# A convolution behind a group norm on 8 cores: the second channel half's group sums go from VectorE to TensorE, and the work up to there is put in another order

## The chip, the cores and the metric

The kernel runs on 8 cores of one Trainium2 chip. Each core computes one image of the batch of 8; the cores share nothing but the memory bandwidth. The metric is the device time of the slowest core in microseconds (us). Below, PE is TensorE (matmul), PEld its weight loads, DVE is VectorE, ACT is ScalarE, POOL is GpSimd and SP the queue that issues the DMAs.

## The reference

```python
# x: (8, 256, 80, 80) f32; W0: (256, 256, 3, 3); lora_A: (8, 256*9); lora_B: (256, 8)
def _gn(v, G=32, eps=1e-5):            # group norm over 8 channels x 80 x 80
    g = v.reshape(B_, G, C_ // G, H_, W_)
    m = jnp.mean(g, axis=(2, 3, 4), keepdims=True)
    s = jnp.var(g, axis=(2, 3, 4), keepdims=True)
    return ((g - m) / jnp.sqrt(s + eps)).reshape(v.shape)
base_out = _conv(v, W0)                # 3x3, stride 1, pad 1
low = _conv(v, A_kern)                 # lora_A as a 3x3 filter with 8 outputs
delta = einsum('or,brhw->bohw', lora_B, low)
out = x + base_out + 2.0 * delta       # with v = _gn(x)
```

## The kernel before, in words

The 256 channels lie as two halves c = 0 and 1 of 128 partitions. In the rows, xs is the image, w_full the filter with the low-rank part merged into it, u the rounded input of the products, ps the PSUM.

The convolution is a Winograd transform along the image's height: six "points" are made from rows of the centred image (DVE: `start_transform` into `common`, `end_transform` into `t_rows`), each is multiplied by its own filter, and the products are added into the output. Numbers are split in two f16 parts, hi and lo: ACT rounds the hi part of u (`round_first_hi`, `round_hi`), DVE subtracts to get the lo part (`round_lo`), and PE runs three passes, hi by hi, hi weights by lo input, lo weights (`lo_w`) by hi input. The points are done in six stages of two points (`UNITS`); a stage has four products (k, co): two points by two output halves. Each product has three taps and, per pass and input half ci, two groups g of 400 columns, each group in a PSUM bank of its own.

Stage 0 is the one that waits for the norm, so it runs ci outermost: all 72 matmuls of half 0 (36 of group 0, 36 of group 1), then the 72 of half 1. Every engine runs its instructions in the order in which they are written here; semaphores join them. For each half c the front does this:

- ACT (`take_stats`) and DVE (`take_pieces`, 400 columns each) take mean and variance records; DVE merges them (BN_AGGR into `turn_in`), and the values of the 8 channels of a group are summed across partitions.
- From the sums DVE makes `neg_mean`, then the squared deviation `dev_in`; it is summed over the group too, and gives `var`.
- ACT takes the root (`take_root`); DVE makes `row_scale` from it in four small steps that depend on one another (`take_scale`).
- ACT and DVE centre the rows in place (`centre`, adding `neg_mean`); DVE transforms; ACT rounds the first hi part, which needs `row_scale`, and PE starts that half's products (`hi_first`).

For half 0 the sum over a group is a matmul of PE with a 128x128 block matrix of ones (`group_ones`, line 970). For half 1 it is DVE's `group_sums`: transpose, reduce, copy, transpose, each waiting for the one before. Ahead of half 0's products PE also runs 12 matmuls on zeros (line 975, `warm`), ahead of everything 16 (line 943).

A DVE instruction that is passed to `take_first_moments` or `take_scale` as `between` is put where the engine would otherwise wait. In the order of before, the part of ACT that matters reads:

```python
            centre(1, 0, 0)
            centre(0, 1, 3)
            take_root(1)
            centre(0, 1, 1)

            act.wait_ge(scale_ready, 2)
            round_first_hi(1)
```

where `centre(half, c, part)` takes 1680 columns for (1, 0, 0), 800 for (0, 1, 3), 1600 for (0, 1, 1).

## Time and profile before

| | |
|---|---|
| time, median of 3 runs | 188.75 us (188.58 to 188.89) |
| the profiled execution's own time | 188.69 us |
| span of its slowest core, core 3 | 186.9 us |
| spans of the 8 cores | 185.3 to 186.9 us |
| PE busy | 169.5 us, 91% of the span |
| DVE busy | 166.5 us, 89% |
| ACT busy | 83.0 us, 44% |

The span runs from the first to the last instruction of a core; 1.8 us of the execution's time lie around it. Busy shares are means over the whole span, so the stage in which an engine waits has to be looked up by itself.

### The profile page before, as it was taken

How to read it: one execution, taken by the hardware profiler on the slowest of the kernel's cores; microseconds unless marked ns; L12 is line 12 of the kernel's file. 1: busy time of each engine (PE TensorE's matmuls, PEld its weight loads, DVE VectorE, ACT ScalarE, POOL GpSimd, SP SyncE). 2: the span in 40 equal slices, each digit the busy share in tenths (PEclk: the TensorE clock that was granted, in tenths of full speed). 3: DMA queues.
4: the chain of work that ended last, by engine and by line, in shares of the span. 5: the costliest groups of instructions: out<-in, count | busy, mean ns of one | idle time of the engine just before them, and what ended most of it. 6: DMA issues, size and time to landing. Idle time of an engine off the chain costs nothing.

```text
span 186.9 us, 2353 instructions; the slowest of 8 cores (185.3 to 186.9 us)
## 1 busy us (share of the span) xinstructions
PE 169.5 (91%) x936; PEld 96.4 (52%) x936; DVE 166.5 (89%) x204; ACT 83.0 (44%) x90; POOL 3.5 (2%) x43
## 2 busy tenths in 40 slices
PE   7855917999999999999999999999999999999980
PEld 4312314455555555555555555555555555555570
DVE  3063998899999999999999999999999999999982
ACT  3838887797769564634374080014550111000000
POOL 5000001000000000000000000000000000000000
PEclk9955555699999999999999999999999999999999
DMA  3999998000000000000000000000000000664727
GB/s 74 274 293 330 325 350 290 10 0 0 2 0 0 4 0 0 0 4 0 0 0 4 0 0 2 0 4 0 0 0 0 4 0 0 260 263 182 307 107 288
DMA packets 2938, 15.76 MB, mean 84 GB/s; under 512 B 344, under 2 KB 352, under 8 KB 2528
## 3 DMA queue, kind: packets, MB, share of 16 engines
q1 hardware_dynamic: 2928, 15.62, 24.0%
q8 instruction: 7, 0.11, 0.2%
q14 instruction: 3, 0.02, 0.0%
HBM read 9.07 MB, written 6.55 MB: 84 GB/s over the span
## 4 chain that ended last, share of the span: by engine, by line
PE 72%; DVE 15%; DMA 5%; issue 2%; ACT 2%; SPq 1%; POOL 0%; DVEq 0%; POOLq 0%
PE ps L986 70%; DMA w_full<-w0t_dram 5%; DVE stats L585 4%; DVE xs L935 2%; DVE common L738 1%; DVE t_rows L754 1%; ACT w_lo L414 1%; DVE w_full L556 1%; PE ps L960 1%; DVE w_lo L710 1%; DVE xs L682 1%; ACT u L460 1%; DVE u L774 1%; SPq L307 0%; PE ps L970 0%
## 5 line engine op out<-in xcount | busy, mean ns | idle before, releaser
L986 PE MATMUL ps<-u,w_hi 128*128 128x395 f16 (+3 forms) x588 | 104.7, 333 | 1.5 <-ACT u L460 1.5
L986 PEld LDWEIGHTS ps<-u,w_hi 128*128 128x128 f16 x588 | 57.5, 99 | 44.2 <-issue 3.4
L986 PE MATMUL ps<-u,w_lo 128*128 128x395 f16 (+3 forms) x294 | 53.9, 329 | 0.0
L986 PEld LDWEIGHTS ps<-u,w_lo 128*128 128x128 f16 x294 | 28.6, 98 | 20.2
L472 ACT ACTIVATE prod<-ps,bias,evac_scale 128x800 f32<-128x800 f32 x16 | 15.5, 1013 | 28.1 <-PE ps L986 15.1
L450 ACT ACTIVATE u<-t_rows,row_scale 128x1600 f16<-128x1600 f32 (+1 forms) x12 | 18.2, 1516 | 13.2 <-DVE t_rows L764 9.6
L774 DVE SCALAR_TENSOR_TENSOR u<-t_rows,row_scale,u 128x1600 f16<-128x1600 f32 (+1 forms) x14 | 22.7, 1642 | 1.2 <-ACT u L460 0.7
L738 DVE SCALAR_TENSOR_TENSOR common<-xs 128x1600 f32<-128x1600 f32 (+2 forms) x16 | 22.5, 1403 | 0.0
L556 DVE SCALAR_TENSOR_TENSOR w_full<-ps,w_full 128x512 f32<-128x512 f32 (+1 forms) x10 | 6.0, 632 | 9.9 <-ACT w_lo L414 8.9
L960 PE MATMUL ps<-common 16*128 16x512 f32 (+1 forms) x20 | 12.9, 811 | 0.7 <-DMA common<-lora_dram 0.7
L804 DVE SCALAR_TENSOR_TENSOR xs<-prod,xs 128x800 f32<-128x800 f32 x12 | 11.2, 984 | 0.0
L470 ACT ACTIVATE prod<-ps,evac_scale 128x800 f32<-128x800 f32 x4 | 3.7, 928 | 16.3 <-PE ps L986 16.3
L836 DVE TENSOR_TENSOR xs<-prod,xs 128x1600 f32<-128x1600 f32 x6 | 10.8, 1822 | 0.1
L427 ACT ACTIVATE xs<-xs,neg_mean 128x1600 f32<-128x1600 f32 (+2 forms) x7 | 10.7, 1539 | 0.1
L935 DVE SCALAR_TENSOR_TENSOR xs<-ps,evac_scale,xs 128x400 f32<-128x400 f32 (+2 forms) x20 | 9.3, 542 | 0.6 <-PE ps L986 0.6
L960 PEld LDWEIGHTS ps<-common 16*128 16x128 f32 (+1 forms) x20 | 5.1, 262 | 6.8 <-issue 5.4
L761 DVE SCALAR_TENSOR_TENSOR t_rows<-common 128x800 f32<-128x800 f32 x8 | 7.9, 993 | 0.3
L585 DVE BATCH_NORM_STATS2 stats<-xs 128x6 f32<-128x400 f32 x16 | 8.1, 562 | 0.0
L436 ACT ACTIVATE w_hi<-w_full,w_scale 128x768 f16<-128x768 f32 x8 | 7.2, 924 | 1.8 <-DVE w_full L576 1.7
L754 DVE SCALAR_TENSOR_TENSOR t_rows<-xs,common 128x400 f32<-128x400 f32 (+2 forms) x8 | 7.9, 987 | 0.1
L925 DVE SCALAR_TENSOR_TENSOR xs<-ps,evac_scale,xs 128x800 f32<-128x800 f32 x8 | 7.8, 1045 | 0.1
L764 DVE SCALAR_TENSOR_TENSOR t_rows<-common 128x800 f32<-128x800 f32 x8 | 7.9, 985 | 0.0
(93 smaller groups left out, 99.7 us busy)
## 6 DMA issues: line engine op xcount, KB each, us to landing
xs<-x_dram SPq DMA_DIRECT2D x6, 800.0 KB, 17.8
out_dram<-xs SPq DMA_DIRECT2D x3, 1600.0 KB, 5.7
xs<-x_dram SPq DMA_DIRECT2D x4, 400.0 KB, 19.7
w_full<-w0t_dram SPq DMA_DIRECT2D x2, 768.0 KB, 7.8
out_dram<-xs SPq DMA_DIRECT2D x1, 800.0 KB, 3.6
w_full<-w0t_dram SPq DMA_DIRECT2D x2, 384.0 KB, 8.8
out_dram<-xs SPq DMA_DIRECT2D x1, 480.0 KB, 3.6
out_dram<-xs SPq DMA_DIRECT2D x1, 320.0 KB, 3.1
```

The source lines that it names most:

```text
L427: nc.scalar.activation(rows, rows, ACT.Identity, bias=neg_mean[:, c:c + 1]).then_inc(act_centred, 1)
L450: nc.scalar.activation(flat(u[:, s % 2, c, 0, tiles_of(g)]), flat(t_rows[:, c, tiles_of(g)]), ACT.Identity, scale=row_scale[:, c:c + 1]).t ...
L472: nc.scalar.activation(dst, src, ACT.Identity, scale=evac_scale[:, j:j + 1], bias=bias[:, SHARE_OF[j], co:co + 1]).then_inc(prod_ready, 1)
L585: nc.vector.bn_stats(stats[:, c, at:at + 2, :].rearrange("p n k -> p (n k)"), quarter(c, q)[:, piece * PIECE:(piece + 1) * PIECE]).then_in ...
L738: nc.vector.scalar_tensor_tensor(out=both_points(common[:, c, tiles], k), in0=two_rows(half, c, near, tiles, k), scalar=scalar, in1=two_ro ...
L754: nc.vector.scalar_tensor_tensor(out=both_points(t_rows[:, c, tiles], k), in0=two_rows(half, c, 0, tiles, k), scalar=A2 * B2, in1=both_poi ...
L774: nc.vector.scalar_tensor_tensor(out=flat(u[:, s % 2, c, 1, tiles_of(g)]), in0=flat(t_rows[:, c, tiles_of(g)]), scalar=row_scale[:, c:c + ...
L804: nc.vector.scalar_tensor_tensor(out=y, in0=plane(part[:, co, :]), scalar=scalar, in1=y, op0=ALU.mult, op1=ALU.add).then_inc(y_done, 1)
L836: nc.vector.tensor_tensor(y, part.rearrange("p c (t w) -> p c t w", w=W), y, ALU.add).then_inc(y_done, 1)
L935: nc.vector.scalar_tensor_tensor(out=y, in0=src, scalar=evac_scale[:, at + row:at + row + 1], in1=y, op0=ALU.mult, op1=ALU.add).then_inc(y ...
L960: nc.tensor.matmul(ps[:, n % 8, 0:cols], lora[0:rows, at:at + P], lora_bb[0:rows, 0:cols], start=True, stop=True).then_inc(delta_ready, 1)
L986: return nc.tensor.matmul(plane(ps[:, bank_of(k, co) + bank, 0:(t1 - t0) * W])[:, :, o0:o1], w[:, ci, UNITS[s][1][k], kw, co * P:(co + 1) ...
```

## The change

- **Half 1's group sums** are made by PE too. `group_sums` and `take_first_moments` go; `take_moments(c, ...)` does both halves. The two small matmuls of half 1 stand amid PE's products of half 0, group 1, in a bank that product (1, 1), group 1, uses: so that product's 9 matmuls are kept back until `var` has been made, and come just ahead of half 1's.
- **DVE's order** for half 1: BN_AGGR, then `round_lo(0, 0, 1)`, then `neg_mean` to `dev_in`, then `begin_first` (centre and the first transform), then `var`. The scale steps of half 1 have nothing between them any more.
- **ACT's order** for half 1: `centre(1, 0, 0)` goes from ahead of `centre(0, 1, 3)` to behind `take_root(1)`.
- **DVE's front**: merge 6 goes ahead of `take_w_scale`, `lo_w(1)` ahead of the last statistics, and `lo_w(2)`, in two halves, into the two waits for half 0's sums (it stood at about 49.9 us). PE's norm matmul goes behind two more of the merge products.
- **Zeros**: 28 matmuls ahead of half 0's sums, and 14 behind them where there were 12.

```diff
-WARM_BANK, WARM_PRODUCTS, WARM_COLS = 3, 12, 256
+LATE_SUMS_BANK, LATE_SUMS_COL = 1, 400
+WARM_BANK, WARM_PRODUCTS, WARM_COLS = 3, (28, 14), 256
...
@@ ACT @@
-            centre(1, 0, 0)
             centre(0, 1, 3)
             take_root(1)
+            centre(1, 0, 0)
             centre(0, 1, 1)
...
@@ DVE @@
-            def group_sums(rows, sums):
...
-            def take_first_moments(*between):
...
+            def take_moments(c, *between):
+                dve.wait_ge(rec_ready, len(ACT_QUARTERS) * (c + 1))
+                dve.wait_ge(pieces_ready, sum(len(pieces) for pieces in DVE_PIECES[:c + 1]))
+                at = slice(c, c + 1)
+                sums = (ps[:, LATE_SUMS_BANK, LATE_SUMS_COL:LATE_SUMS_COL + 3] if c else
+                        ps[:, NORM_BANK, NORM_COL:NORM_COL + 3])
+                if c:
+                    dve.wait_ge(sums_ready, 2)
+                nc.vector.bn_aggr(turn_in[:, 0:2], stats[:, c, 0:RECORDS[c]].rearrange("p n k -> p (n k)")
                                   ).then_inc(sums_wanted, 1)
                 between[0]()
-                dve.wait_ge(sums_ready, 1)
+                dve.wait_ge(sums_ready, 2 * c + 1)
...
                 between[1]()
-                dve.wait_ge(sums_ready, 2)
+                dve.wait_ge(sums_ready, 2 * c + 2)
...
                     if c == 1:
-                        dve.wait_ge(act_centred, 3)
+                        dve.wait_ge(act_centred, 2)
...
+            merge(6)
             take_w_scale()
-            merge(6)
+            merge(7)
             lo_w(0)
-            merge(7)
-            take_pieces(0, range(2))
             merge(8)
-            take_pieces(0, range(2, PIECES))
             merge(9)
+            take_pieces(0, range(PIECES))
+            lo_w(1)
             take_pieces(0, range(PIECES, len(DVE_PIECES[0])))
-            take_first_moments(lambda: lo_w(1), lambda: None)
+            take_moments(0, lambda: lo_w(2, slice(0, TAP_COLS // 2)), lambda: lo_w(2, slice(TAP_COLS // 2, TAP_COLS)))
...
-            round_lo(0, 0, 1)
-            take_moments(1)
-            take_scale(1, lambda: centre(0, 1, 2), lambda: start_transform(0, 1, 0, 0),
-                       lambda: end_transform(0, 1, 0, 0))
+            def begin_first():
+                centre(0, 1, 2)
+                start_transform(0, 1, 0, 0)
+                end_transform(0, 1, 0, 0)
+            take_moments(1, lambda: round_lo(0, 0, 1), begin_first)
+            take_scale(1, lambda: None, lambda: None, lambda: None)
...
-            for n in range(2, FOLDED):
-                lo_w(n)
+            lo_w(3)
...
@@ PE @@
-                if n == MERGES + 1:
+                if n == 8:
...
+            for _ in range(WARM_PRODUCTS[0]):
+                nc.tensor.matmul(ps[:, WARM_BANK, 0:WARM_COLS], warm[:, 0:P], warm[:, P:], start=True, stop=True)
...
+            for w, hl in ((w_hi, 0), (w_hi, 1), (w_lo, 0)):
+                first_products(0, 0, w, hl, PRODUCTS)
+            first_products(0, 1, w_hi, 0, PRODUCTS[:3])
+            group_sum(3, turn_in[:, 0:2], LATE_SUMS_BANK, LATE_SUMS_COL)
+            first_products(0, 1, w_hi, 1, PRODUCTS[:3])
+            group_sum(4, dev_in[:, 0:1], LATE_SUMS_BANK, LATE_SUMS_COL + 2)
+            first_products(0, 1, w_lo, 0, PRODUCTS[:3])
+            pe.wait_ge(var_ready, 2)
+            for w, hl in ((w_hi, 0), (w_hi, 1), (w_lo, 0)):
+                first_products(0, 1, w, hl, PRODUCTS[3:])
+            for g in range(NG):
+                for w, hl in ((w_hi, 0), (w_hi, 1), (w_lo, 0)):
+                    first_products(1, g, w, hl, PRODUCTS)
```

`first_products` is the loop body of before, for the products that it is given; `group_sum` waits for `sums_wanted` and issues one matmul of `group_ones`.

How the instructions stand, in two places. First **ACT around the root of half 1**: xs<-xs,neg_mean are the centres, std<-var the root, u<-t_rows,row_scale the first hi parts of half 1. Before:

```order
L501 ACTIVATE evac_scale<-evac_table,w_power 128x14
L427 ACTIVATE xs<-xs,neg_mean 128x1680 [waits halo_ready,mean_ready]
L427 ACTIVATE xs<-xs,neg_mean 128x800 [waits halo_ready,mean_ready]
L420 ACTIVATE std<-var 128x1 [waits var_ready]
L427 ACTIVATE xs<-xs,neg_mean 128x1600 [waits halo_ready,mean_ready]
L460 ACTIVATE u<-t_rows,row_scale 128x5x80 [waits t_first,scale_ready]
L460 ACTIVATE u<-t_rows,row_scale 128x5x80 [waits t_ready]
```

and in the changed kernel:

```order
L497 ACTIVATE evac_scale<-evac_table,w_power 128x14
L423 ACTIVATE xs<-xs,neg_mean 128x800 [waits halo_ready,mean_ready]
L416 ACTIVATE std<-var 128x1 [waits var_ready]
L423 ACTIVATE xs<-xs,neg_mean 128x1680 [waits halo_ready,mean_ready]
L423 ACTIVATE xs<-xs,neg_mean 128x1600 [waits halo_ready,mean_ready]
L456 ACTIVATE u<-t_rows,row_scale 128x5x80 [waits t_first,scale_ready]
L456 ACTIVATE u<-t_rows,row_scale 128x5x80 [waits t_ready]
```

The 1680-column centre has moved from two places ahead of the root to the place behind it; between the root and the first hi part there are now two centres where there was one.

Second **DVE around the moments of half 1**: turn_in is the aggregate, u<-t_rows,row_scale,u is `round_lo(0, 0, 1)`. Before:

```order
L774 SCALAR_TENSOR_TENSOR u<-t_rows,row_scale,u 128x800 [waits hi_ready]
L644 BN_AGGR turn_in<-stats 128x2 [waits pieces_ready,rec_ready]
L591 STREAM_TRANSPOSE turned<-turn_in 128x32 [waits stat_step]
L593 TENSOR_REDUCE grouped<-turned 128x4 [waits stat_step]
L596 COPY spread<-grouped 128x32 [waits stat_step]
L599 STREAM_TRANSPOSE turn_out<-spread 128x32 [waits stat_step]
L646 TENSOR_SCALAR neg_mean<-turn_out 128x1 [waits stat_step]
L648 TENSOR_SCALAR var_part<-turn_out 128x1
L651 TENSOR_TENSOR deviation<-turn_in,neg_mean 128x1 [waits mean_ready]
L653 TENSOR_TENSOR dev_in<-deviation 128x1 [waits stat_step]
```

and in the changed kernel:

```order
L607 BN_AGGR turn_in<-stats 128x2 [waits sums_ready,pieces_ready,rec_ready]
L743 SCALAR_TENSOR_TENSOR u<-t_rows,row_scale,u 128x800 [waits hi_ready]
L611 TENSOR_SCALAR neg_mean<-ps 128x1 [waits sums_ready]
L613 TENSOR_SCALAR var_part<-ps 128x1
L616 TENSOR_TENSOR deviation<-turn_in,neg_mean 128x1 [waits mean_ready]
L618 TENSOR_TENSOR dev_in<-deviation 128x1 [waits stat_step]
L649 TENSOR_SCALAR xs<-xs,neg_mean 128x880 [waits mean_ready]
L707 SCALAR_TENSOR_TENSOR common<-xs 128x5x80 [waits act_centred,dve_centred]
L723 SCALAR_TENSOR_TENSOR t_rows<-xs,common 128x5x80 [waits base_first]
L622 TENSOR_SCALAR var<-ps,var_part 128x1 [waits sums_ready]
L631 RECIPROCAL root<-std 128x1 [waits std_ready]
```

The four steps of the group sum behind `turn_in` are gone (and four more behind `dev_in`), `round_lo` stands behind the aggregate, and `var` comes behind the centre and the first transform, which stood behind it before.

## Rows read from the trace of the kernel before

**Rows 1.** Spans of two cores, with their mean granted TensorE clock.

```profile
core 2: 186.8 us, clock 0.932
core 3: 186.9 us, clock 0.925
```

**Rows 2.** Chain that ended last, core 3: start us, us, what.

```profile
49.15 129.30 PE ps L986 x762
```

**Rows 3.** PE in order of time, core 3: start, duration us, [idle before <-releaser].

```profile
26.88 0.56 PE L970 MATMUL ps<-turn_in,group_ones 128*128 128x2 f32 x2 [3.79 <-DVE turn_in L620]
...
28.56 2.72 PE L975 MATMUL ps<-warm 128*128 128x256 f16 x12
32.42 5.95 PE L986 MATMUL ps<-u,w_hi 128*128 128x400 f16 x24 [1.15 <-ACT u L460]
...
46.84 4.52 PE L986 MATMUL ps<-u,w_hi 128*128 128x400 f16 x24 [0.33 <-ACT u L460]
```

**Rows 4.** PE in order of time, core 2.

```profile
32.50 4.23 PE L986 MATMUL ps<-u,w_hi 128*128 128x400 f16 x24 [1.15 <-ACT u L460]
...
46.91 1.19 PE L986 MATMUL ps<-u,w_hi 128*128 128x400 f16 x6 [1.48 <-ACT u L460]
```

**Rows 5.** One stretch of core 3: busy times by engine, then PEclk, DMA share, GB/s.

```profile
34.00:35.00 1.00, 1.00 (x4) 0.45 (x3) 1.00 (x3) 1.00 (x2) 0.00 (x0) 0.50 0.00 0
```

**Rows 6.** ACT in order of time, core 3, around half 1's root.

```profile
40.78 2.71 ACT L427 ACTIVATE xs<-xs,neg_mean 128x1680 f32<-128x1680 f32 x2
44.08 0.20 ACT L420 ACTIVATE std<-var 128x1 f32<-128x1 f32 x1 [0.60 <-DVE var L655]
44.19 1.61 ACT L427 ACTIVATE xs<-xs,neg_mean 128x1600 f32<-128x1600 f32 x1
46.15 0.63 ACT L460 ACTIVATE u<-t_rows,row_scale 128x400 f16<-128x400 f32 x1 [0.35 <-DVE row_scale L675]
...
47.79 1.61 ACT L427 ACTIVATE xs<-xs,neg_mean 128x1600 f32<-128x1600 f32 x1
```

**Rows 7.** ACT's centres by shape: xcount | busy us, mean ns | idle before.

```profile
L427 ACT ACTIVATE xs<-xs,neg_mean 128x1600 f32<-128x1600 f32 x4 | 6.4, 1612 | 0.0
...
L427 ACT ACTIVATE xs<-xs,neg_mean 128x1680 f32<-128x1680 f32 x2 | 3.4, 1680 | 0.0
```

**Rows 8.** DVE in order of time, core 3, from half 1's last statistics on.

```profile
40.03 1.03 DVE L774 SCALAR_TENSOR_TENSOR u<-t_rows,row_scale,u 128x800 f16<-128x800 f32 x1
40.98 0.39 DVE L644 BATCH_NORM_AGGREGATE turn_in<-stats 128x2 f32<-128x54 f32 x1
...
42.33 0.15 DVE L646 TENSOR_SCALAR neg_mean<-turn_out 128x1 f32<-128x1 f32 x1
...
42.71 0.16 DVE L653 TENSOR_TENSOR dev_in<-deviation 128x1 f32<-128x1 f32 x1
...
43.97 0.67 DVE L682 TENSOR_SCALAR xs<-xs,neg_mean 128x880 f32<-128x880 f32 x1
...
46.04 0.58 DVE L738 SCALAR_TENSOR_TENSOR common<-xs 128x400 f32<-128x400 f32 x1
46.65 0.57 DVE L754 SCALAR_TENSOR_TENSOR t_rows<-xs,common 128x400 f32<-128x400 f32 x1
```

**Rows 9.** DVE in order of time, core 3, the front.

```profile
18.93 0.69 DVE L556 SCALAR_TENSOR_TENSOR w_full<-ps,w_full 128x512 f32<-128x512 f32 x1 [0.82 <-PE ps L960]
...
26.65 0.95 DVE L710 SCALAR_TENSOR_TENSOR w_lo<-w_full,w_scale,w_hi 128x768 f16<-128x768 f32 x1
27.52 0.15 DVE L624 TENSOR_SCALAR neg_mean<-ps 128x1 f32<-128x1 f32 x1
...
28.73 0.22 DVE L635 TENSOR_SCALAR var<-ps,var_part 128x1 f32<-128x1 f32 x1 [0.68 <-PE ps L970]
```

**Rows 10.** ACT in order of time, core 3: half 0's filter part 2.

```profile
25.66 0.92 ACT L436 ACTIVATE w_hi<-w_full,w_scale 128x768 f16<-128x768 f32 x1
```

**Rows 11.** DVE in order of time, core 2: half 0's aggregate.

```profile
26.40 0.40 DVE L620 BATCH_NORM_AGGREGATE turn_in<-stats 128x2 f32<-128x54 f32 x1 [0.41 <-ACT u L402]
```

More of the change, by code:

```diff
@@ L167, in build @@
         dev_in = sb("dev_in", [P, 32], F32)
-        dev_out = sb("dev_out", [P, 32], F32)
         ps = ctx.enter_context(nc.psum_tensor("ps", [P, 8, 512], F32))
@@ L627, in take_first_moments @@
                                                    ALU.max, ALU.add))
-                dve.wait_ge(mean_ready, 1)
+                dve.wait_ge(mean_ready, c + 1)
                 small_step(nc.vector.tensor_tensor(deviation[:, at], turn_in[:, 0:1], neg_mean[:, at], ALU.add))
@@ L705, in take_w_scale, with lo_w @@
                                         ).then_inc(w_scale_ready, 1)
-            def lo_w(n):
+            def lo_w(n, part=slice(0, TAP_COLS)):
                 dve.wait_ge(whi_ready, n + 1)
-                nc.vector.scalar_tensor_tensor(out=w_part(w_lo, n), in0=g_tile(n), scalar=w_scale[:],
-                                               in1=w_part(w_hi, n), op0=ALU.mult, op1=ALU.subtract
-                                               ).then_inc(wlo_ready, 1)
+                ins = nc.vector.scalar_tensor_tensor(out=w_part(w_lo, n)[:, part], in0=g_tile(n)[:, part],
+                                                     scalar=w_scale[:], in1=w_part(w_hi, n)[:, part], op0=ALU.mult,
+                                                     op1=ALU.subtract)
+                if part.stop == TAP_COLS:
+                    ins.then_inc(wlo_ready, 1)
             def lo_w_pair(s):
@@ L971, in _ @@
                                  start=True, stop=True).then_inc(sums_ready, 1)
-            pe.wait_ge(merged, WARM_BANK + 1)
-            for _ in range(WARM_PRODUCTS):
+            for _ in range(WARM_PRODUCTS[1]):
                 nc.tensor.matmul(ps[:, WARM_BANK, 0:WARM_COLS], warm[:, 0:P], warm[:, P:], start=True, stop=True)
@@ new lines, in group_sum, with first_products @@
+            def group_sum(n, rows, bank, col):
+                pe.wait_ge(sums_wanted, n)
+                nc.tensor.matmul(ps[:, bank, col:col + rows.shape[1]], group_ones[:], rows,
+                                 start=True, stop=True).then_inc(sums_ready, 1)
+            def first_products(ci, g, w, hl, products):
+                for k, co in products:
+                    if w is w_lo:
+                        if g + co == 0:
+                            pe.wait_ge(wlo_ready, 2 * ci + k + 1)
+                    elif g + hl + k + co == 0:
+                        pe.wait_ge(hi_first, ci + 1)
+                    elif (k, co) == ((1, 0) if g + hl == 0 else (0, 0)):
+                        pe.wait_ge(lo_ready if hl else hi_ready, done(0, ci, g))
+                    if w is w_hi and g + hl + co == 0:
+                        pe.wait_ge(whi_ready, 2 * ci + k + 1)
+                    for kw in TAP_ORDER:
+                        mm = product(0, k, co, GROUPS[g], kw, w, hl, ci,
+                                     ci + hl == 0 and w is w_hi and kw == 1,
+                                     ci == NC - 1 and w is w_lo and kw == 2)
+                    if ci == NC - 1 and g == NG - 1 and w is w_lo:
+                        mm.then_inc(pe_done, 1)
```

56 lines of the change are left out of this document (1 added, 55 removed).

## The prediction, made before the changed kernel had run

> **What bounds the kernel now.** I read the spans of the cores first: core 3 is the slowest and the profiled one, core 2 is 0.1 us shorter and serves as a second witness [rows 1]. The chain that ended last comes next: from 49.15 us on it is one piece of 762 matmuls of PE, 129.30 us long, 0.17 us each [rows 2]. Up to there PE in order of time shows one last wait, 0.33 us, which ends at 46.84 when half 1's first product starts [rows 3]. From that start to the end of the span core 3 takes 186.9 - 46.84 = 140.1 us, and core 2, which starts at 46.91 behind a wait of 1.48 us, takes 186.8 - 46.91 = 139.9 us [rows 1, 3, 4]. So the time is the start of half 1's first product plus 140 us, and what the front does counts only as far as it moves that start.
>
> TensorE's clock is not what sets it. Core 3's granted clock stands at 0.50, the 1.2 GHz level, at 34 us [rows 5], and its first 24 products take 5.95 us; on core 2 the same 24 take 4.23 us [rows 3, 4]. Core 2 is 1.7 us ahead by that and hands it all back as waits; its half 1 starts 0.07 us later than core 3's. The start is set by DVE and ACT: half 1's first rounding on ACT waits 0.35 us for `row_scale`, runs from 46.15 for 0.63 us, and PE starts 0.06 us behind it [rows 3, 6].
>
> **The change, step by step, on core 3.** I call n the start of half 1's `neg_mean` (42.33 before) and R the start of half 1's root (44.08 before).
>
> *The group sums leave DVE.* Before, `round_lo(0, 0, 1)` starts at 40.03, the aggregate at 40.98, `neg_mean` at 42.33 [rows 8]. Neighbours on DVE overlap by 0.08 us (40.03 + 1.03 is 41.06, the next starts at 40.98). After, the aggregate starts at 40.03, `round_lo` 0.31 later, and `neg_mean` is free to start 0.95 after that: n = 41.3. The sum has to come from PE by then: the aggregate ends at 40.42, and a sum of PE takes 0.56 us [rows 3], so 41.0 if PE has arrived. PE has 45 products ahead of it. At 0.17 us they take 7.65 us from the first product at 32.42, thus 40.1: just in time. **n moves by -1.03 us.**
>
> *From n to R.* Before, 44.08 - 42.33 = 1.75 us [rows 6, 8]. After, `dev_in` starts at n + 0.38 as before and the centre 0.08 behind it; it is 0.67 us long and the transform waits for its end, n + 1.16 with 0.03 for the hand-over. (The 800 columns on ACT, which the transform also awaits, now follow `neg_mean` directly; ACT ended them 1.16 us after n before, 40.78 + 2.71 [rows 6], so no later.) The transform's two steps go at 0.61 and 0.49 (46.04 to 46.65, and 0.57 less the overlap) [rows 8]; `var` takes 0.22 [rows 9], the hand-over to ACT 0.03. PE's second sum stands behind nine products, 1.53 us, and its own 0.56, so n + 2.1, in time. R = n + 0.46 + 0.70 + 0.04 + 0.61 + 0.49 + 0.22 + 0.03 = n + 2.55. **That is +0.80 us**: `var` waits behind the centre and the transform, which cover the sum but are longer than it.
>
> *From R to the product.* Before, 46.84 - 44.08 = 2.76 us: the root, one centre of 1600 columns, a wait of 0.35, the rounding [rows 6]. After, the 1680-column centre lies in between too: 0.11 to the next start after the root, then 1.68 - 0.09, 1.61 - 0.09 [rows 7] (neighbours on ACT overlap by 0.09: 44.08 + 0.20 is 44.28 and the next starts at 44.19 [rows 6]), 0.63 for the rounding, 0.06 to PE: 3.91 us. **That is +1.15 us.** `row_scale` would have been there early: root 0.20, then four dependent steps of 0.19 (two of them lie between 42.33 and 42.71 [rows 8]), so R + 1.0. Before, the 1680 columns ran from 40.78 in time that ACT had to spare; now ACT stands idle from n + 1.16 to R and does them while PE waits. ACT does not bring the rounding forward: at 46.15 it sat idle ahead of it although the next centre, at 47.79, needed nothing but the long-made mean of half 0 [rows 6].
>
> The Trainium skill's page "PSUM — Partial Sum Buffer", section "Engine vs sequencer instructions", says that the queues of ScalarE and VectorE are strict first in, first out. By that rule both centres are paid in full; could the rounding overtake them, the gate would open at R + 1.8 and PE's own work would decide. This case's rows say the same as the rule (0.35 us idle in front of ready work).
>
> *PE behind n.* Nine products, the second sum, nine more, then the nine kept back: 27 x 0.17 + 0.56 = n + 5.15, against the gate at n + 2.55 + 3.91 = n + 6.46. So the two sums and the kept-back product cost nothing: a wait of 1.3 us covers them. Without that wait they would cost 1.1 us. Such a wait didn't slow what follows on core 2 (1.48 us, then 139.9 us to the end).
>
> *The rest of the path.* The lo part of half 1 follows the second rounding (0.63 us, 0.54 behind the first) and 1.05 us of DVE, R + 5.5; PE asks for it 12 products in, R + 5.95. `lo_w(2)` no longer stands behind it on DVE (0.95 us), so DVE is ahead from there on and no new wait arises; being ahead gains nothing either, since PE has no waits there [rows 2].
>
> *The front.* How much earlier do half 0's products start? Above, the idle 0.82 us goes and `lo_w(1)`, 0.95, comes in [rows 9], close to even. The floor is ACT: `lo_w(2)`'s first half stands ahead of `neg_mean` and needs ACT's rounding of that filter, which ends at 25.66 + 0.92 = 26.58 [rows 10]; half of 0.95 behind it is 27.06, against 27.52 [rows 9]: at best 0.45 us. On core 2 ACT's statistics already held DVE, 0.41 us idle [rows 11], and nothing is gained. The second half of `lo_w(2)` lies in the 0.68 us wait [rows 9]. From below 0, from above 0.45; the slowest core counts and is the one least likely to gain, so **-0.2 us**. The zeros: 28 of them at 2.72 / 12 = 0.23 us [rows 3] are 6.4 us, in a stretch where PE had nothing to do; the 14 instead of 12 close the gap ahead of the products, 1.15 us before, by about 0.45 and make it likelier that the clock is up at the first product. That is worth nothing beyond PE's being in time for the sum.
>
> **Sum**: -1.03 + 0.80 + 1.15 - 0.20 = +0.72 us. On the profiled execution's 188.69 (span and 1.8 us around it) that is 189.4; the median of the runs, 188.75, stands 0.06 above it, which I leave in the range. With the bounds of the front (0 and 0.45) it is 189.15 to 189.6.
>
> **The rivals.**
>
> 1. *PE too late for the sum.* If the clock is still at 1.2 GHz for as long as core 3's was (1.7 us lost on 24 products), the sum comes at 41.8 + 0.56 instead of 41.0, n = 42.4, and the time gains another 1.1 us: 190.4 to 190.7. It decides from a loss of about 0.65 us on, since from there the sum is later than `round_lo` (40.1 + 0.65 + 0.56 = 41.3). For it: core 3 had the low clock at its first product, and idle PE between the 28 zeros and the sums may let the clock fall. Against it: the longer second batch and the shorter gap, and that core 2 had the full clock with less. 0.16.
>
> 2. *Not slower: the front comes much earlier.* Were both waits of DVE (0.82 and 0.68) gained in full, 1.5 us, half 1 would start at 46.84 + 0.92 - 1.5 = 46.26, and the time would be 188.1. It decides from 0.92 us of gain on. Against it stand ACT's 26.58 and the input's arrival on core 2; for it, only that I reckoned one core's arrival times. 0.12.
>
> 3. *No difference to speak of.* The front gains 0.5 to 1.2 us: 188.4 to 189.1, for instance if a group sum costs half of its 0.56 at full clock: 0.28 on each of half 0's two. 0.15. The Trainium skill's page "TensorE: Matmul & The Clock Gate", section "Single matmul latency", gives (219 + N)/1.2 ns at the low level and (398 + N)/2.4 at the high one: for 2 columns 184 and 167 ns, by which a sum hardly gains. No row here shows such a sum at the high level.
>
> **How the numbers follow.** My forecast has 0.57, the rivals 0.16, 0.12 and 0.15. The predicted time is the forecast's, 189.4 us, its own range 189.15 to 189.65. The range that holds 8 in 10 takes in most of rival 3 and half of rival 1: 188.5 to 190.4. Within 0.2% (0.38 us, about what a measurement of this kernel can tell from no change) is rival 3, 0.15; faster is rival 2, 0.12; slower is the rest, 0.73.
>
> **What would show it.** In the changed trace ACT has, between the root and half 1's first rounding, 1680 and 1600 columns back to back, with no idle ahead of the rounding; PE's wait ahead of half 1's first product is 1.0 to 1.6 us, released by that rounding; the first product starts near 47.5, 6.4 us behind `neg_mean`; from there to the end 140 us. If rival 1 holds, DVE is idle ahead of `neg_mean`, released by PE. I am wrong if the rounding starts less than 3 us after the root, if half 0's products start over 0.5 us earlier on the slowest core, or if PE waits again behind half 1's start.

## The result, and the profile after

The changed kernel takes 191.44 us (median of six runs), the kernel before 188.82 (median of six): a ratio of 1.0147, 95% interval 1.0115 to 1.018, so some 2.6 us slower. The prediction was 189.4, in a range of 188.5 to 190.4: the direction was right, the size was not, and the time lies above the range. The profiled execution took 191.17 us; its slowest core is core 2. In some runs the cores of one die, or of both, show a lower mean clock and longer spans; the ratios leave those runs out, and where an experiment had no others, only the spans of the other die's cores or the starts before 50 us are read.

Spans of three cores after, which answer to [rows 1]:

```profile
core 0: 188.5 us, clock 0.987
...
core 2: 189.4 us, clock 0.977
core 3: 188.3 us, clock 0.940
```

The chain of waits that ended last is on core 2, and answers to [rows 2]:

```profile
49.20 0.62 ACT u L456
...
49.87 131.34 PE ps L960 x774
```

PE again runs in one piece to the end, now from 49.87 us. From half 1's first product to the end it is 189.4 - 49.87 = 139.5 us, against 140.1 before [rows 1, 3]. So, as the prediction said, the question is only what moved that start, and it moved by 49.87 - 46.84 = 3.03 us.

ACT around half 1's root on core 2, which answers to [rows 6]:

```profile
43.58 0.96 ACT L423 ACTIVATE xs<-xs,neg_mean 128x800 f32<-128x800 f32 x1 [1.44 <-DVE neg_mean L611]
45.99 0.20 ACT L416 ACTIVATE std<-var 128x1 f32<-128x1 f32 x1 [1.45 <-DVE var L622]
46.10 3.20 ACT L423 ACTIVATE xs<-xs,neg_mean 128x1680 f32<-128x1680 f32 x2
49.20 1.14 ACT L456 ACTIVATE u<-t_rows,row_scale 128x400 f16<-128x400 f32 x2
```

The two centres stand back to back, 3.20 us, and the rounding follows without idle time. DVE on core 2 in half 1, which answers to [rows 8]:

```profile
43.38 0.16 DVE L611 TENSOR_SCALAR neg_mean<-ps 128x1 f32<-128x1 f32 x1 [0.62 <-PE ps L974]
...
43.85 0.67 DVE L649 TENSOR_SCALAR xs<-xs,neg_mean 128x880 f32<-128x880 f32 x1
...
45.74 0.21 DVE L622 TENSOR_SCALAR var<-ps,var_part 128x1 f32<-128x1 f32 x1
```

`neg_mean` waits 0.62 us for PE. PE itself on core 2, in order of time (the first rows are the merge products and the norm matmul, then half 0's two group sums, the 14 zeros, the first products, half 1's first sum, and half 1's first product); it answers to [rows 3, 4]:

```profile
5.25 13.16 PE L932 MATMUL ps<-common 16*128 16x512 f32 x16 [0.53 <-DMA common<-lora_dram]
18.35 0.59 PE L926 MATMUL ps<-squares,ones 128*128 128x6 f32 x2
...
28.49 0.38 PE L945 MATMUL ps<-turn_in,group_ones 128*128 128x2 f32 x2 [0.95 <-DVE turn_in L607]
...
29.75 2.49 PE L949 MATMUL ps<-warm 128*128 128x256 f16 x14
33.68 5.99 PE L960 MATMUL ps<-u,w_hi 128*128 128x400 f16 x24 [1.43 <-ACT u L456]
...
43.06 0.28 PE L974 MATMUL ps<-turn_in,group_ones 128*128 128x2 f32 x2
...
49.87 4.24 PE L960 MATMUL ps<-u,w_hi 128*128 128x400 f16 x24 [1.80 <-ACT u L456]
```

Put beside core 3 of before, which was the slowest there, the 3.03 us come apart at the points that the prediction used:

| stretch | before, core 3 | after, core 2 | moved | predicted |
|---|---|---|---|---|
| half 0's first product | 32.42 | 33.68 | +1.26 | -0.20 |
| from there to `neg_mean` of half 1 (n) | 9.91 | 9.70 | -0.21 | -1.03 |
| n to the root (R) | 1.75 | 2.61 | +0.86 | +0.80 |
| R to half 1's first product | 2.76 | 3.88 | +1.12 | +1.15 |
| from there to the end | 140.06 | 139.53 | -0.53 | 0 |

(The prediction's "n moves by -1.03" holds half 0's first product fixed, so it belongs to the second row.) The two rows from n to half 1's first product are right to 0.06 us. The first two, on PE's side, are wrong by 1.46 and 0.82 us, and the last row gave back half a microsecond that the prediction did not have.

**The front.** PE's norm matmul starts at 18.35 on core 2; before it stood at 16.27 on core 3. It now has eight merge products (16 instructions) ahead of it instead of six, and they ran from 5.25 to 18.3: 13.16 / 16 = 0.82 us an instruction. Its results feed DVE's weight scale and through it ACT's rounding of the filters. In the trace of core 2 that is one late row behind the other, first DVE, then ACT:

```profile
18.98 0.16 DVE L655 TENSOR_REDUCE w_sum<-ps 128x1 f32<-128x4 f32 x1 [1.47 <-PE ps L926]
...
20.07 0.15 DVE L671 TENSOR_SCALAR w_scale<-w_inverse 128x1 f32<-128x1 f32 x1
...
28.91 0.16 DVE L611 TENSOR_SCALAR neg_mean<-ps 128x1 f32<-128x1 f32 x1
```

```profile
20.26 0.94 ACT L432 ACTIVATE w_hi<-w_full,w_scale 128x768 f16<-128x768 f32 x1 [3.37 <-DVE w_scale L671]
```

ACT idles for 3.37 us. On core 3 the same 16 instructions were done earlier and the norm matmul was at 16.14:

```profile
5.81 10.41 PE L932 MATMUL ps<-common 16*128 16x512 f32 x16 [1.09 <-DMA common<-lora_dram]
16.14 0.59 PE L926 MATMUL ps<-squares,ones 128*128 128x6 f32 x2
...
32.38 5.96 PE L960 MATMUL ps<-u,w_hi 128*128 128x400 f16 x24 [1.28 <-ACT u L456]
```

There half 0's first product starts at 32.38, as before (32.42) [rows 3]: without a late norm matmul the front is worth nothing on that core, within the bounds of 0 to 0.45 that the prediction gave it. On the six cores whose norm matmul was not late it lies between 0.66 us earlier and 0.31 us later than on the same core before. The low speed of the merge products is not new. In the kernel before, core 7 had it too (9.75 us for 12 instructions, 0.81 each), but with 12 instructions ahead the norm matmul still had to wait 0.98 us for ACT, and nothing was lost:

```profile
5.46 9.75 PE L960 MATMUL ps<-common 16*128 16x512 f32 x12 [0.74 <-DMA common<-lora_dram]
16.19 0.56 PE L954 MATMUL ps<-squares,ones 128*128 128x6 f32 x2 [0.98 <-ACT w_lo L414]
```

**PE's arrival at half 1's sum.** On core 2 the 24 first products take 5.99 us, as they did on core 3 before (5.95) [rows 3]; the sum starts at 43.06 instead of 33.68 + 45 x 0.17 = 41.3, and DVE waits. On core 0 of the same execution they take 4.23, and there it is PE that waits for DVE's aggregate (0.45 us):

```profile
33.62 4.23 PE L960 MATMUL ps<-u,w_hi 128*128 128x400 f16 x24 [0.93 <-ACT u L456]
...
41.85 0.38 PE L974 MATMUL ps<-turn_in,group_ones 128*128 128x2 f32 x2 [0.45 <-DVE turn_in L607]
```

The granted clock of core 2 before and behind its 14 zeros (busy times by engine, then PEclk, DMA share, GB/s):

```profile
28.00:29.00 1.00, 0.38 (x2) 0.30 (x2) 0.95 (x4) 1.00 (x1) 0.00 (x0) 1.00 1.06 330
...
31.00:32.00 1.00, 1.00 (x6) 0.57 (x4) 0.96 (x5) 1.00 (x2) 0.46 (x2) 0.50 0.32 128
34.00:35.00 1.00, 1.00 (x5) 0.46 (x4) 0.43 (x1) 1.00 (x2) 0.00 (x0) 0.50 0.06 16
```

It is 1.00, the 2.4 GHz level, behind the 28 zeros; half 0's two sums bear that out, with 0.38 us each where such a sum takes 0.56 us at a listed 0.50 on core 3 before [rows 3]. From 28 to 30 us PE is busy for less than half of the time, and the clock falls while the 14 zeros that ought to hold it run: 0.50, the 1.2 GHz level, from 31 us on. The zeros are done at 32.2, and PE idles 1.43 us up to its first product. On five of the eight cores (2, 3, 4, 6 and 7) the 24 first products take 5.9 us or more.

### The profile page after: what moved, and what is told of

It reads as the page before. It is cut to its first block, busy times and chain, and to the rows that moved or that the text cites. A ratio compares the mean times of both kernels' runs of the same rounds, so it can differ in the third digit from the quotient of the medians.

```text
span 189.4 us, 2414 instructions; the slowest of 8 cores (187.2 to 189.4 us)
## 1 busy us (share of the span) xinstructions
PE 177.8 (94%) x970; PEld 101.7 (54%) x970; DVE 165.9 (88%) x197; ACT 82.4 (44%) x90; POOL 4.5 (2%) x43
## 4 chain that ended last, share of the span: by engine, by line
PE 83%; DVE 8%; issue 3%; DMA 2%; ACT 2%; SPq 0%; POOL 0%; DVEq 0%; ACTq 0%; POOLq 0%
PE ps L960 74%; PE ps L932 8%; DVE stats L581 2%; DVE xs L907 2%; DMA common<-lora_dram 2%; DVE w_lo L677 1%; ACT xs L423 1%; ACT u L456 1%; DVE common L707 1%; DVE t_rows L723 1%; DVE w_full L552 1%; DVE xs L649 1%; POOL common L348 0%; PE ps L926 0%; DVE turn_in L607 0%
## 5 line engine op out<-in xcount | busy, mean ns | idle before, releaser
L932 PE MATMUL ps<-common 16*128 16x512 f32 (+1 forms) x20 | 16.1, 986 | 0.5 <-DMA common<-lora_dram 0.5
L423 ACT ACTIVATE xs<-xs,neg_mean 128x1600 f32<-128x1600 f32 (+2 forms) x7 | 10.6, 1542 | 1.4 <-DVE neg_mean L611 1.4
L932 PEld LDWEIGHTS ps<-common 16*128 16x128 f32 (+1 forms) x20 | 6.3, 327 | 8.5 <-issue 7.3
L677 DVE SCALAR_TENSOR_TENSOR w_lo<-w_full,w_scale,w_hi 128x768 f16<-128x768 f32 (+1 forms) x9 | 8.0, 917 | 0.4 <-ACT w_hi L432 0.4
L730 DVE SCALAR_TENSOR_TENSOR t_rows<-common 128x800 f32<-128x800 f32 x8 | 7.9, 992 | 0.3
```

The costliest lines, as they stand in the source:

```text
L423: nc.scalar.activation(rows, rows, ACT.Identity, bias=neg_mean[:, c:c + 1]).then_inc(act_centred, 1)
L677: ins = nc.vector.scalar_tensor_tensor(out=w_part(w_lo, n)[:, part], in0=g_tile(n)[:, part], scalar=w_scale[:], in1=w_part(w_hi, n)[:, par ...
L932: nc.tensor.matmul(ps[:, n % 8, 0:cols], lora[0:rows, at:at + P], lora_bb[0:rows, 0:cols], start=True, stop=True).then_inc(delta_ready, 1)
```

## The experiments

The theory behind them has three terms: **late norm** (two merge products more ahead of the norm matmul delay half 0 on cores where they run at the low speed), **late sum** (PE at the low clock in its first products reaches half 1's first sum too late, the prediction's rival 1), and **centre in the way** (the 1680 columns between root and rounding, the prediction's main term). The rivals to it are named in the expectations. Edits are against the changed kernel unless it says otherwise.

**Runs 1 to 4: one part at a time.** These four ran beside the kernel before, not beside the changed one. What is given for them is the longest span among cores 4 to 7, as the median of the runs; for the kernel before it is 187.0 us. The changed kernel's 2.6 us are the measure.

Run 1 puts the norm matmul back to its place, and takes the weight scale ahead of merge 6.

```diff
-                if n == 8:
+                if n == MERGES + 1:
...
-            merge(6)
             take_w_scale()
+            merge(6)
```

> The changed kernel with the norm matmul back where it was on PE (two merge products earlier) and merge 6 back behind the filter's scale on DVE; all else as changed. Theory 'late norm': on cores whose PE runs the merge products at the low clock, the norm matmul is asked for at 18.3 us instead of about 16.2, and such a core is the slowest of the eight. Then no core has the norm matmul later than 16.5 us, half 0's first product starts no later than 32.7 us on any core, and the time falls by 0.9 to 1.3 us to 190.1 to 190.5. Theory 'late input or slow sums' (the front was late because the input landed late, or because the clock was low at the first products): the time stays at 191.2 to 191.6.

The expected fall did not come: 189.8 us, 2.8 above before. The norm matmul is early on all cores (14.4 to 16.5), but half 0's first product is at 32.4 to 34.4. The four merge products left behind it now take 6.33 us of PE, and on DVE the merges that wait for them stand in front of half 0's statistics, which before lay between the merges. So it was not an undo: the place of the norm matmul and DVE's order belong together. That the late norm costs time is therefore not shown here but by runs 4 and 6.

Run 2 moves the 1680-column centre behind the first rounding.

```diff
             take_root(1)
-            centre(1, 0, 0)
             centre(0, 1, 1)
...
             round_first_hi(1)
+            centre(1, 0, 0)
             centre(1, 0, 1)
...
```

> The changed kernel with ACT's 1680-column centre behind the first roundings of half 1 instead of between the root and them; all else as changed. Theory 'centre in the way': the gate of half 1's first product opens 2.3 instead of 3.9 us behind the root, PE's own work (5.15 us behind neg_mean) then sets it, and the time falls by 1.2 to 1.4 us to 190.0 to 190.2. Theory 'only the front counts': half 1's start is held by something else by then, and the time stays within 0.3 us of 191.4.

The longest span is 187.95, about 1.0 above before. ACT on core 7, one of the cores with a late norm matmul (18.50), and PE behind it:

```profile
46.30 0.20 ACT L416 ACTIVATE std<-var 128x1 f32<-128x1 f32 x1 [1.45 <-DVE var L622]
46.41 1.61 ACT L423 ACTIVATE xs<-xs,neg_mean 128x1600 f32<-128x1600 f32 x1
47.93 1.18 ACT L456 ACTIVATE u<-t_rows,row_scale 128x400 f16<-128x400 f32 x2
```

```profile
33.83 6.15 PE L960 MATMUL ps<-u,w_hi 128*128 128x400 f16 x24 [1.75 <-ACT u L456]
...
48.59 4.24 PE L960 MATMUL ps<-u,w_hi 128*128 128x400 f16 x24 [0.20 <-ACT u L456]
```

From root to rounding it is 1.63 us instead of 3.21, so the changed kernel had paid the centre in full. The Trainium skill's page "PSUM — Partial Sum Buffer", section "Engine vs sequencer instructions", has ScalarE's queue strictly first in, first out; the two traces agree, since the rounding went ahead only when it was written ahead. But PE waits just 0.20 us here: it is now late itself, with 6.15 us for its 24 first products, and `neg_mean` on this core waits 0.80 us for its sum. What is left above before is not this centre's any more.

Run 3 is both edits together.

> Both edits: the norm matmul early and the 1680-column centre behind the roundings. If the two theories are right and independent, the gains add: 191.4 - 1.1 - 1.3 = 189.0, with a range of 188.6 to 189.4, about the kernel before. If one cause only hid the other, the time is no better than the better of the two runs alone, near 190.1.

188.05 us, 1.0 above before: the late front of run 1 and the gain of run 2, one on the other, and no better than run 2 alone.

Run 4 changes one number: 24 instead of 16 zeros ahead of PE's merge products (`EARLY_PRODUCTS`).

> The changed kernel with 24 instead of 16 matmuls on zeros ahead of the merge products; all else as changed. Theory 'late norm': more zeros bring the clock up on every core by the time of the merge products, the norm matmul starts at 16.0 to 17.0 us on all eight, and the time falls by 0.7 to 1.2 us to 190.2 to 190.7; the slowest core is no longer one whose granted clock is listed as 0.97 or more. Rival: the clock at the merge products does not matter, or the zeros themselves push the merge products back: 191.4 or later.

188.85, 1.85 above before where the change cost 2.6: a gain at the lower end of what was expected. The norm matmul is at 14.9 to 16.5 on all eight cores; the 24 first products still take 5.8 to 6.3 us on seven of them. The 24 zeros also close the idle time of some 0.5 to 1.1 us that PE had ahead of its first merge product. PE on core 5:

```profile
5.93 10.33 PE L932 MATMUL ps<-common 16*128 16x512 f32 x16
16.19 0.59 PE L926 MATMUL ps<-squares,ones 128*128 128x6 f32 x2
```

**Run 5, the other way: 2 zeros there.**

> The changed kernel with 2 instead of 16 zeros ahead of PE's merge products. Theory (the norm matmul is late where the merge products run at the low clock, and that is decided by what PE did ahead of them): the merge products run at 0.7 us an instruction on nearly all cores and the norm matmul lies at 18.2 us or later there, against two or three cores of eight with 16 zeros. Rival (the cores that are late have late inputs): two or three cores late as in the changed kernel.

All eight cores have the norm matmul at 18.26 to 18.87. PE on core 0:

```profile
5.35 13.16 PE L932 MATMUL ps<-common 16*128 16x512 f32 x16 [3.61 <-DMA common<-lora_dram]
18.44 0.59 PE L926 MATMUL ps<-squares,ones 128*128 128x6 f32 x2
```

So what PE did before decides the speed of the merge products, not when the inputs came, for their first one starts at 5.1 to 5.8 us with 2 zeros as with 16: with 2 zeros 8 of 8 cores are late; with 16, in three traces of the changed order, 9 of 24; with 24, in ten traces, none of 80 (the latest is 17.3).

**Run 6: the norm matmul alone, in the kernel before.**

```diff
-                if n == MERGES + 1:
+                if n == 8:
...
-            take_w_scale()
             merge(6)
+            take_w_scale()
             lo_w(0)
```

> The kernel before with one edit: on PE the norm matmul stands behind the eighth merge product instead of the sixth, and on DVE the seventh merge goes ahead of the weight scale, as in the changed kernel; all else as before. Theory (late norm): on cores where the merge products run at the low clock (0.7 us an instruction) the norm matmul moves from 16.2 to about 18.3 us, half 0's first product and the end come 0.8 to 1.3 us later there, and the slowest core's time rises by that, to 189.5 to 190.1; cores where they run at the full clock move by under 0.3 us. Rival (the lateness of the first products comes from the new order of DVE's statistics and the first group sums, not from the norm matmul): the time stays within 0.3 us of the kernel before.

190.29 us against 189.44 for the kernel before on the same chip: a ratio of 1.0042 (1.003 to 1.0055), +0.85 us. The four cores with a norm matmul at 18.4 and later have spans of 188.0 to 188.4, the other four 186.9 to 187.4. Core 6 is one of the late ones:

```profile
5.36 13.17 PE L960 MATMUL ps<-common 16*128 16x512 f32 x16 [0.64 <-DMA common<-lora_dram]
18.45 0.59 PE L954 MATMUL ps<-squares,ones 128*128 128x6 f32 x2
...
33.95 5.81 PE L986 MATMUL ps<-u,w_hi 128*128 128x400 f16 x24 [1.20 <-ACT u L460]
```

This shows the late norm by itself, with no other edit than the merge on DVE that goes with it.

**Run 7: the old front under the new half 1.** The place of the norm matmul, DVE's order up to half 0's moments, the weights' lo parts and the 12 zeros are as in the kernel before.

```diff
-WARM_BANK, WARM_PRODUCTS, WARM_COLS = 3, (28, 14), 256
+WARM_BANK, WARM_PRODUCTS, WARM_COLS = 3, (0, 12), 256
...
+            take_w_scale()
             merge(6)
-            take_w_scale()
-            merge(7)
             lo_w(0)
+            merge(7)
+            take_pieces(0, range(2))
             merge(8)
+            take_pieces(0, range(2, PIECES))
             merge(9)
-            take_pieces(0, range(PIECES))
-            lo_w(1)
             take_pieces(0, range(PIECES, len(DVE_PIECES[0])))
...
```

> The changed kernel with the front of the kernel before put back (place of the norm matmul, DVE's order up to half 0's moments, the weights' lo parts, 12 zeros between the sums and the first products); half 1's sums on PE, the kept-back product and both centres between root and rounding stay as changed. Theory: the front's 1.2 us on the slowest core goes, and what is left is the trade in half 1, between +0.9 us (PE in time for half 1's first sum) and +2.0 us (PE late by 1.1 us where its first products run at the low clock): 189.7 to 190.8. Rival (front costs nothing, all of the loss is in half 1): the time is that of the changed kernel within 0.3 us, 191.1 to 191.7. Other rival (front is all of it): 188.5 to 189.0.

190.93 against 189.44, ratio 1.0078 (1.0053 to 1.0102): +1.5 us, in the middle of the +0.9 to +2.0 that the theory gave. All eight cores have 24 first products of 6.0 to 6.9 us, so the late sum is everywhere: n comes 9.8 to 10.6 us behind half 0's first product, against 9.9 before. On such cores the sums on PE gain nothing, and the centre is paid. PE on core 4, the slowest:

```profile
33.54 6.76 PE L961 MATMUL ps<-u,w_hi 128*128 128x400 f16 x24 [1.15 <-ACT u L456]
...
50.51 4.24 PE L961 MATMUL ps<-u,w_hi 128*128 128x400 f16 x24 [1.80 <-ACT u L456]
```

**Run 8: the centre late and 24 first zeros.** Runs 2 and 4 together.

> The changed kernel with two edits: the 1680-column centre moved behind half 1's first rounding on ACT, and 24 zeros instead of 16 ahead of PE's merge products. Theory (two causes: on some cores the norm matmul comes late because the two merge products more ahead of it run at the low clock; on all cores the 1680-column centre stands between root and rounding): both are gone, the norm matmul lies at 15 to 16.6 us on every core, the cores agree within 0.7 us, half 1's first product comes behind a wait of under 0.5 us, the spans are 186.0 to 186.9, and the time is 0.3 to 1.0 us under that of the kernel before. Rival (the group sums on PE and the kept-back product cost time by themselves): spans stay at 187.2 or more, the time at or above that of the kernel before.

A miss: a ratio of 1.0025 (1.0002 to 1.0047), some 0.5 us above the kernel before. The norm matmul is at 15.2 to 17.0 and PE's wait ahead of half 1 is 0.22 us at most, as expected. But on seven cores the 24 first products take 5.8 to 6.9 us, n comes up to 10.6 us behind the first product, and with the centre out of the way nothing hides it. The late sum was a term of its own, which that expectation had left out.

**Run 9: 22 instead of 14 zeros ahead of the first products, on top of run 8.**

```diff
-WARM_BANK, WARM_PRODUCTS, WARM_COLS = 3, (28, 14), 256
+WARM_BANK, WARM_PRODUCTS, WARM_COLS = 3, (28, 22), 256
```

> As the run with the late centre and 24 first zeros, with 22 instead of 14 zeros between half 0's second group sum and its first products. Theory (the granted clock falls because PE stands idle for 0.8 to 2.2 us between the 14 zeros and the first products, and this makes PE late for half 1's first sum by up to 1.1 us): the gap closes to under 0.7 us, the 24 first products take 4.2 to 4.6 us on more of the cores, and the time falls by 0.3 to 1.0 us more. Rival (the clock has fallen because of idle time before the sums, ahead of these zeros, and they do not bring it back): the products still take 5.9 us on most cores and the time is that of the run with 14 zeros within 0.3 us, or later if the zeros delay the first product.

188.71 us against 189.44: a ratio of 0.9961 (0.9946 to 0.9976), 0.7 us faster than the kernel before, and the only version here with a time below it. Whether the kernel before would gain by the same zeros was not run; on its core 2 the full clock at the first products brought nothing [rows 4]. The 24 first products take 4.23 to 4.60 us on all eight cores, n is 8.3 to 9.1 us behind the first product. PE on core 3, the slowest:

```profile
29.86 4.34 PE L949 MATMUL ps<-warm 128*128 128x256 f16 x22
34.04 4.23 PE L960 MATMUL ps<-u,w_hi 128*128 128x400 f16 x24
...
47.61 4.24 PE L960 MATMUL ps<-u,w_hi 128*128 128x400 f16 x24
```

and the end of its chain, whose long piece now reaches back over the start of half 1:

```profile
44.67 134.28 PE ps L960 x792
```

There is no wait ahead of half 1 any more. On core 3 the 22 zeros take 4.34 us, most of it at the low clock, and the first product follows them without idle time, 4.63 us behind the second sum, where it is 4.1 on core 4, on which nothing delays it. But that delay doesn't reach n, which comes 12.86 us behind the start of the zeros on both cores.

**Run 10: nothing but the zeros (24 and 22); the centre stays where the change put it.** This leaves the prediction's own terms without the two that missed. The kernel was run four times, the first three of them for the starts alone.

> The changed kernel with nothing but its zeros changed: 24 instead of 16 ahead of the merge products and 22 instead of 14 ahead of half 0's first products; the 1680-column centre stays between root and rounding. Theory (three separate terms: late norm matmul, low clock at the first products, centre in the way): the first two are gone and only the third is left, so neg_mean of half 1 comes 8.7 to 9.1 us behind half 0's first product on every core (9.9 before), half 1's first product 6.49 us behind neg_mean (4.51 before), and the time is 0.7 to 1.2 us above that of the kernel before, which is what the prediction's own terms give without its front. Rival (the late centre is what made the run with 22 zeros fast and the zeros do nothing for the changed order): the time is 2.2 us or more above.

> The changed kernel with 24 and 22 zeros, the centre between root and rounding as changed; a second run of it, since the first fell where the clock was held low on both dies. Theory (three separate terms): time 0.7 to 1.2 us above the kernel before and 1.2 to 2.0 us under the changed kernel on the same chip. Rival (the zeros do nothing for the changed order): within 0.4 us of the changed kernel.

> The changed kernel with 24 and 22 zeros and the centre between root and rounding as changed; third run of it. From the traces of the first two: neg_mean 8.2 to 9.0 us behind half 0's first product, half 1's first product 6.48 behind neg_mean, at 46.9 to 48.9 us. Theory (three separate terms): 0.6 to 1.2 us above the kernel before. Rival (zeros do nothing for the changed order): 2.2 us or more above.

> The changed kernel with 24 and 22 zeros and the centre between root and rounding as changed; fourth run of it, for its time. From the traces: half 1's first product at 46.9 to 48.9 us, 1.0 to 1.5 us behind that of the kernel before on the slowest core, and from there to the end up to 0.5 us less. Theory (three separate terms): 0.6 to 1.2 us above the kernel before. Rival (zeros do nothing for the changed order): 2.2 us or more above.

In all four traces n is 8.2 to 9.0 us behind half 0's first product and half 1's first product 6.47 to 6.49 behind n. The fourth has the time: 190.24 us against 189.38, ratio 1.0043 (1.0027 to 1.0059), +0.86. PE on core 0, the slowest:

```profile
29.41 4.86 PE L949 MATMUL ps<-warm 128*128 128x256 f16 x22
34.06 4.42 PE L960 MATMUL ps<-u,w_hi 128*128 128x400 f16 x24
...
48.76 4.24 PE L960 MATMUL ps<-u,w_hi 128*128 128x400 f16 x24 [1.45 <-ACT u L456]
```

PE waits 1.45 us for the rounding. Only the centre's place separates this kernel from run 9's, which has no such wait: +0.86 against -0.7 us, each measured beside the kernel before on its own chip, so the centre in the way costs some 1.6 us. The +0.86 is not the centre's price, but what half 1's whole new order costs when PE is in time. The 0.92 that the prediction's terms give for it agrees partly by luck, as the end of the span is shorter by half a microsecond too.

**Runs 11 to 13.** 18 zeros instead of 22 (twice), and the changed kernel and run 9's kernel once more beside them.

> As the run with the late centre, 24 first zeros and 22 zeros ahead of the first products, with 18 zeros there. Theory (22 zeros keep the clock up but on some cores end after the first product could start, by 0.3 to 0.7 us): 18 end earlier, and the time is that of the run with 22 or up to 0.4 us less, if the clock still holds; if 18 leave enough idle time for the clock to fall, the 24 first products take 5.9 us on several cores and the time is 0.5 to 1.0 us more.

> Late centre, 24 first zeros, 18 zeros ahead of the first products; a second run. From the trace of the first, in which three of eight cores had 24 first products of 5.9 us and more: 0.2 to 0.6 us above the run with 22 zeros, about the time of the kernel before. Rival (zeros that end late are what costs): 0.1 to 0.4 us under the run with 22.

> The changed kernel again, as the measure for the runs beside it: 2.2 to 2.9 us above the kernel before.

> Late centre, 24 first zeros, 22 zeros ahead of the first products, on a second chip: 0.4 to 1.0 us under the kernel before, as on the first (ratio 0.9961).

Only the starts are read here. With 18 zeros the 24 first products take 5.9 us or more on five of 16 cores, with 22 on none of 48 (4.75 at most), so 18 are too few. The changed kernel again has four cores with the norm matmul at 18.35 and later, whose half 1 starts at 49.1 to 50.2 us; with 24 and 22 zeros and the centre late it starts at 44.3 to 46.8 on that chip.

The late sum by itself can be as dear as the late norm: core 7 in this second trace of the changed kernel has its norm matmul at 17.12, but 24 first products of 6.92 us, n 10.63 us behind the first of them, and starts half 1 at 49.71.

**What adds up.** Each term can be read from runs that differ in little else. Late norm: +0.85 us in the kernel before (run 6). Late sum: run 9 differs from run 8 in eight zeros and is 1.2 us faster by the ratios, on the same chip; run 10 differs from run 4 in the same zeros, +0.86 against +1.85. In the traces with 14 zeros it is 0.5 to 1.6 us a core, 9.70 - 8.99 = 0.7 on core 2 of the changed kernel. Centre in the way: 1.6 us (run 10 against run 9), and without it the new order gains 0.7. Half 1's order with PE in time, 0.86, with a late norm of 0.85 and a late sum of 1.0 to 1.2 on top of it, makes 2.7 to 2.9; the change costs 2.6, with an interval of 2.2 to 3.4. That the terms add up like this is worked out from separate kernels, in part on different chips; that there is nothing else in it isn't shown.

## Why the prediction was wrong, point by point

- **What bounds the kernel**: right. The time is half 1's first product plus 140 us; after, it is 139.5. The missing half a microsecond is partly a gap that was there before and was overlooked: half 1's first 24 products took 4.52 us on core 3 [rows 3] where 4.24 is their undisturbed time, and the chain of before breaks off at just that place [rows 2]. ACT's second rounding on core 3 of before had to wait for DVE's second transform:

```profile
47.26 0.63 ACT L460 ACTIVATE u<-t_rows,row_scale 128x400 f16<-128x400 f32 x1 [0.48 <-DVE t_rows L754]
```

In the changed kernel the two roundings follow each other at once (1.14 us for both), since the transforms are done while ACT centres. It is not the moved `lo_w(2)`: run 7 has it back behind half 1's start, and its 24 products take 4.24. So "PE has no waits there" was wrong by 0.3 us; where the rest of the half microsecond comes from isn't shown.
- **The front, -0.20**: the step that failed most. On the slowest core it was +1.26. The working looked at DVE and ACT and priced the zeros, and it never followed the norm matmul, which the diff moves behind two merge products on PE. No row of it priced the merge products. With 0.82 us an instruction, four instructions more make 3.3 us, less the wait for ACT that was there before (0.98 on core 7): 2.3, of which 1.26 reaches half 0's first product (in run 6 too, on the mean of its cores with a late norm against those without). "The slowest core counts" was written, but the bound was worked out on core 3, where the merge products ran faster (12 instructions in 6.58 us) and the norm matmul waited 4.28 us for ACT.
- **n by -1.03, "just in time"**: failed in the way that rival 1 described. It was given 0.16, against the longer second batch of zeros. The rival's mechanism is what the trace shows, its size was less than the 1.1 us it gave: 0.62 us of waiting on core 2, n - first product 9.70 where the working gave 8.88, 0.82 more. It reckoned the sum at 0.56 us, and amid products it took 0.28. What failed is the judgement that 14 zeros behind 28 would hold the clock. At the full clock the step is nearly right: 8.99 on the cores where the products take 4.23.
- **n to R, +0.80**: +0.86. **R to the product, +1.15**: +1.12, both centres in full; run 2 takes them apart.
- **PE behind n is covered**: right. PE waited 1.80 us ahead of half 1 on core 2, and the two sums with the kept-back product stay under it.
- **Rivals 2 and 3** (front earlier): not on the core that set the time. A group sum does cost less than 0.56 us at the full clock, 0.38 and amid products 0.28, yet DVE's `lo_w` half stands ahead of `neg_mean` and nothing came of it on half 0. By the formulas of the Trainium skill's page "TensorE: Matmul & The Clock Gate", section "Single matmul latency", given there for a bf16 matmul, one of 2 columns takes an estimated 184 ns at the low level and 167 at the high one. The sum here is a pair of f32 matmuls, and the rows show it fall from 0.56 to 0.38 us; the measurement decides.
- **The range**: rival 1 and the front were taken as alternatives. They happened on the same core and added, 1.46 + 0.82 above the forecast's terms, less the half microsecond at the end. The range is said to take in half of rival 1, but it ends at 190.4, where that rival's 190.4 to 190.7 begins. None of the three signs of being wrong asked for a front that comes later.

## What to carry to other kernels

When a change puts more work ahead of an instruction on an in-order engine, price that work at the slowest speed that any core of the trace shows, and take the slack from that same core: here it was 0.98 us on core 7 and 4.28 on core 3, and the core that was slowest before said nothing about the one that would be slowest after. An engine that takes on a step which others wait for must be shown to arrive in time at both of its clock levels; filler that keeps the clock up is part of the change, and its number can be worth more than the step itself (run 9 against run 8: 1.2 us). Undoing one line of a reordered front isn't an undo when another engine's order was written around it.

## What the runs showed that was not expected

- The clock at which PE's merge products run differs from core to core and from execution to execution with the same program; with 24 zeros in place of 16 in front of them the norm matmul was early on all cores (80 of 80), with 2 it was late on all (8 of 8).
- The record of the granted clock starts at 1.00, and on some cores it stays there up to 30 us while the instructions take as long as where 0.50 is listed: the last two merge products, four instructions behind the norm matmul, take 2.92 us on core 2 after, with 1.00 listed, and 2.92 on core 3, with 0.50. In these first stretches the duration of the rows is to be trusted, not the column; it also fits that the listed mean clock is highest on the two cores with a late norm (0.977 and 0.987, against 0.95 at most).
- Zeros that delay the work can still gain by it. In run 9 the 22 zeros last up to the first product on six of eight cores, and put it off by half a microsecond on the slowest; the 24 products behind them take 4.23 us there instead of some 5.95, and half 1's sum is in time.
